# Row maxima two pairs ahead at first, four later; five score banks in the last chunk

**Profiler page.** The page is one execution under the profiler, slowest core; times in us unless marked ns, Lnnn a source line. Parts: engine busy times, 40 slices in busy tenths (PEclk is TensorE's granted clock), DMA queues, the critical chain, the costliest instruction groups (busy, mean ns, idle before and its releaser), DMA issues.

```text
span 602.0 us, 11657 instructions
## 1 busy us (share of the span) xinstructions
PE 558.3 (93%) x4488; PEld 301.6 (50%) x4488; DVE 464.7 (77%) x683; ACT 400.8 (67%) x814; POOL 121.9 (20%) x158
## 2 busy tenths in 40 slices
PE   2788999999999999999999999898999987989996
PEld 0353343344334433433443343356766765968885
DVE  5797997999999999999999994615445558695565
ACT  1326887888888888888888888753556553335441
POOL 5000000000000000000000000402366552177852
PEclk9989999999999999999999999998999999899999
DMA  8864200000122100000000000100050030032101
GB/s 314 216 121 127 79 25 25 25 26 26 34 52 69 44 1 1 1 2 2 1 2 2 1 1 1 36 2 17 19 175 28 10 105 2 1 97 88 50 5 35
DMA packets 19482, 28.09 MB, mean 47 GB/s; under 512 B 5570, under 2 KB 13316, under 8 KB 18404
## 3 DMA queue, kind: packets, MB, share of 16 engines
q1 hardware_dynamic: 19428, 27.35, 16.1%
HBM read 20.78 MB, written 0.52 MB: 35 GB/s over the span
## 4 chain that ended last, share of the span: by engine, by line
PE 73%; DVE 19%; ACT 3%; issue 3%; DMA 2%; SPq 0%; DVEq 0%
PE bank L658 23%; PE bank L669 19%; DVE mxp L1232 11%; PE pairS L747 5%; PE pairS L911 5%; PE bank L929 3%; PE pairS L797 3%; PE bank L824 2%; PE bank L911 2%; PE bank L810 2%; DMA ctx<-ctxT 2%; ACT Pb L1024 2%; PE bank L601 2%; PE pairS L677 1%; DVE Pb L1314 1%
## 5 line engine op out<-in xcount | busy, mean ns | idle before, releaser
L1232 DVE TENSOR_REDUCE mxp<-pairS 128x1 f32<-128x1024 f32 x256 | 308.2, 1222 | 20.3 <-PE pairS L652 19.2
L1024 ACT ACTIVATE Pb<-bank 128x512 f32<-128x512 f32 x512 | 278.2, 597 | 47.1 <-PE bank L658 23.8
L658 PE MATMUL bank<-qparts,kparts 64*128 64x512 f32 x512 | 184.2, 447 | 9.2 <-DVE mxp L1232 2.9
L652 PE MATMUL pairS<-kparts,qparts 64*128 64x512 f32 x512 | 183.5, 451 | 4.5 <-DVE mxp L1232 3.4
L669 PE MATMUL bank<-Pb,V 128*32 128x256 f32 x2048 | 160.3, 390 | 1.2 <-ACT accS L1010 1.2
L658 PEld LDWEIGHTS bank<-qparts,kparts 64*128 64x128 f32 x512 | 75.7, 184 | 109.1 <-ACT Pb L1024 59.9
L669 PEld LDWEIGHTS bank<-Pb,V 128*32 128x32 f32 x2048 | 42.0, 108 | 87.6 <-issue 47.2
L652 PEld LDWEIGHTS pairS<-kparts,qparts 64*128 64x128 f32 x512 | 75.4, 186 | 10.1 <-DVE mxp L1232 5.8
L466 POOL CAST mparts<-mneg 128x8 fp32r<-128x8 f32 x16 | 3.1, 196 | 350.3 <-DVE mneg L1240 350.3
L1303 DVE TENSOR_REDUCE smx<-pairS 128x2 f32<-128x512 f32 x32 | 21.8, 687 | 30.5 <-PE pairS L797 30.5
L481 POOL TENSOR_TENSOR Pb<-Pb,srd 128x512 f32<-128x512 f32 x32 | 33.3, 1039 | 56.5 <-DVE srd L1308 56.1
(11 more groups left out here) (187 smaller groups left out, 705.3 us busy)
## 6 DMA issues: line engine op xcount, KB each, us to landing
ctx<-ctxT SPq DMA_DIRECT2D x4, 2048.0 KB, 10.7
wU<-w_up SPq DMA_DIRECT2D x18, 256.0 KB, 2.9
wD<-w_down SPq DMA_DIRECT2D x18, 128.0 KB, 2.4
wA<-w_qk SPq DMA_DIRECT2D x8, 256.0 KB, 2.7
qparts<-qh SPq DMA_DIRECT2D x120, 16.0 KB, 1.8
wO<-w_out SPq DMA_DIRECT2D x8, 128.0 KB, 2.1
kparts<-kvh SPq DMA_DIRECT2D x32, 32.0 KB, 2.0
wV<-w_v SPq DMA_DIRECT2D x2, 512.0 KB, 4.5
```

Of the source, the lines that this page charges most:

```text
L652: last = mm(dst[:, i * 512:(i + 1) * 512], qparts[rows, at:at + P], kparts[c // NCH][rows, k:k + 512], start=True, stop=True)
L658: mm(dst[:], kparts[g // NCH][rows, s * P:(s + 1) * P], qparts[rows, g * CW:(g + 1) * CW], start=True, stop=True).then_inc(exp_filled, 1)
L1024: A(PT[:, s % 8, :], src, ACT.Exp, scale=1.0 / np.sqrt(XD)).then_inc(exp_free, 1)
L1232: nc.vector.reduce_max(mxp[:, c % 2 * NBLK + blk, kp:kp + 1], pairS[n % 2][:], AX).then_inc(max_free, 1)
```

**Timings so far.**

| | us |
|---|---|
| median of 3 runs | 604.72 (599.29 to 612.7) |
| profiled execution, its time | 603.77 |
| its span in the trace | 602.0 |
| PE (TensorE) busy | 558.3 (93%) |
| DVE (VectorE) busy | 464.7 (77%) |
| ACT (ScalarE) busy | 400.8 (67%) |
| POOL (GpSimd) busy | 121.9 (20%) |
| DVE, maxima of the pairs (L1232), x256 | 308.2, 1222 ns each |
| ACT, exponentials (L1024), x512 | 278.2, 597 ns each |
| PE, scores (L658), x512 | 184.2, 447 ns each |
| PE, scores for the maxima (L652), x512 | 183.5, 451 ns each |
| PE, product with the values (L669), x2048 | 160.3, 390 ns each |

**Task.**

```python
def _L0_xattn_ref(q, kv, mem, w_q, w_kv, w_concat):      # kv and mem are both ctx_1024
    c = jnp.concatenate([mem, kv], axis=1)
    qh = (q @ w_q).reshape(B, L, N_HEAD, D_HEAD).transpose(0, 2, 1, 3)
    kvp = c @ w_kv
    k, v = (kvp[..., :D_HEAD], kvp[..., D_HEAD:])
    attn_score = jnp.einsum('bhid,bjd->bhij', qh, k) / np.sqrt(D_HEAD)
    attn_prob = jax.nn.softmax(attn_score, axis=-1)
    out = jnp.einsum('bhij,bjd->bhid', attn_prob, v)
    out = out.transpose(0, 2, 1, 3).reshape(B, L, D)
    return out @ w_concat

x = x + _L0_xattn_ref(_layernorm(x, axis=-1), ctx_1024, ctx_1024, ...)
x = x + _L0_attn_ref(_layernorm(x, axis=-1), ...)
x = x + _L0_ffn_ref(_layernorm(x, axis=-1), ...)
```

**Modification.** In the prologue only two pairs of the second chunk are made, not four. The maxima then run two pairs ahead; one more pair is made by itself ahead of step 6 of the second chunk, and one more in the third chunk, after which they run four ahead as before. In the last chunk the scores go round five banks instead of three, the two added ones being the pair that holds no other work; the sums of the chunk before go to the second half of `OFF`; the output product of batch 0, its norm and its transposes come at later steps; both sides of the product with the values follow each other every fourth step instead of every second. Behind the last step a product for the values of the self attention comes ahead of its first queries and keys.

```diff
-LEAD = NBLK + 1
+LEAD = 2
+ONE_MORE_AT = ((1, 6), (2, 6))
...
-       ("max", 1, 0, 0), ("max", 1, 0, 1), ("max", 1, 0, 2), ("qT", 1, 1), ("max", 1, 0, 3),
+       ("max", 1, 0, 0), ("max", 1, 0, 1), ("qT", 1, 1), 
        ("rows", 0)]
...
-AHEAD_OF = [(c, blk, kp) for c in range(1, NCHUNK) for blk in range(NBLK) for kp in range(NPAIR_K)][NPAIR_K:]
+AHEAD_OF = [(c, blk, kp) for c in range(1, NCHUNK) for blk in range(NBLK) for kp in range(NPAIR_K)][LEAD:]
...
 def pair_at(g, s):
 
-    n = (g * KT + s) // 2
+    n = (g * KT + s) // 2 + sum(at <= (g, s) for at in ONE_MORE_AT)
     return AHEAD_OF[n] if n < len(AHEAD_OF) else None
+
+
+def one_more(g, s):
+
+    return AHEAD_OF[(g * KT + s) // 2 + ONE_MORE_AT.index((g, s))]
...
+LAST_RING = 5
+CLOSE_AT, MEAN_AT, PARTS_AT = 2, 13, 25
...
+        max_pair_of_sums = MAX_TURN["sums", NCHUNK - 2] % 2
+        LAST = [EXP[(EXP_TURN["s", NCHUNK - 1, 0] + i) % 3] for i in range(3)] + [
+            pairS[max_pair_of_sums][:, i * 512:(i + 1) * 512] for i in range(2)]
...
+            def last_bank(s):
+
+                if s < 3:
+                    return exp_bank(("s", NCHUNK - 1, s))
+                if s < LAST_RING:
+                    pe.wait_ge(max_free, MAX_TURN["sums", NCHUNK - 2])
+                else:
+                    have(("s", NCHUNK - 1, s - LAST_RING))
+                return LAST[s % LAST_RING]
...
+            def max_both(*what):
+                dst = max_ready(*what)
+                for i in range(2):
+                    max_half(*what, i, dst, (FOR_EXP, FOR_MAX)[i])
...
             for g in range(NCHUNK):
                 for s in range(KT):
-                    if s == SUMS_AT and g:
+                    if s == SUMS_AT and 0 < g < NCHUNK - 1:
                         sums(g - 1, max_bank(("sums", g - 1))).then_inc(max_filled, 1)
-                    if s == 2 and g == NCHUNK - 1:
-                        close_T(0)
-                    if s == 8 and g == NCHUNK - 1:
-                        close_product(0)
-                    if s == 20 and g == NCHUNK - 1:
-                        norm_batch_T(3, 0, OFF)
+                    if g == NCHUNK - 1:
+                        if s == CLOSE_AT:
+                            close_T(0)
+                        if s == SUMS_AT:
+                            sums(g - 1, OFF[:, 512:1024]).then_inc(max_filled, 1)
+                        if s == MEAN_AT - 1:
+                            pe.wait_ge(max_free, len(MAX_TURN))
+                            close_product(0)
+                        if s == PARTS_AT - 1:
+                            norm_batch_T(3, 0, OFF)
...
+                    if (g, s) in ONE_MORE_AT:
+                        max_both(*one_more(g, s))
...
-                        here, there = exp_bank(("s", g, s)), exp_bank(("s", g, s + 1))
+                        here, there = last_bank(s), last_bank(s + 1)
...
-                    for side in (APART if g == NCHUNK - 1 else SIDES_AT[s // 4]).get(s % 4, ()):
+                    for side in (AT_ONCE if g == NCHUNK - 1 else SIDES_AT[s // 4]).get(s % 4, ()):
...
-            pe.wait_ge(max_free, len(MAX_TURN))
             pe.wait_ge(xl_done, 1)
+            values(("v", 0, 0), SB[0])
+            have(("s", G - 1, 28))
             rows_of(0, 0, PJ[0][:, first], first, q_ps)
+            have(("s", G - 1, 29))
             rows_of(0, 1, PJ[1][:, first], first, k_ps)
-            values(("v", 0, 0), SB[0])
...
@@ VectorE, last chunk @@
-                    if s == 2 and g == NCHUNK - 1:
+                    if s == CLOSE_AT and g == NCHUNK - 1:
                         oT_move()
                         for i in range(2):
                             high(wAh[i], wA[i], wA_in[i], wA_hi)
+                    if s == MEAN_AT and g == NCHUNK - 1:
                         close(0)
                         for i in range(2):
                             high(wVh[i], wV[i], wV_in[i], wV_hi)
-                    if s == 20 and g == NCHUNK - 1:
+                    if s == PARTS_AT and g == NCHUNK - 1:
                         x_parts(OFF[:, 0:512])
```

More of the change, by code:

```diff
@@ L104, in turns @@
                 exp_turn[what] = len(exp_turn)
+            if (g, s) in ONE_MORE_AT:
+                max_turn[("max", *one_more(g, s))] = len(max_turn)
             exp_turn["s", g, s] = len(exp_turn)
@@ L698, in _ @@
             pe.wait_ge(ident_done, 1)
+            def max_both(*what):
+                dst = max_ready(*what)
+                for i in range(2):
+                    max_half(*what, i, dst, (FOR_EXP, FOR_MAX)[i])
             for what in PRO:
                 if what[0] == "max":
-                    dst = max_ready(*what[1:])
-                    for i in range(2):
-                        max_half(*what[1:], i, dst, (FOR_EXP, FOR_MAX)[i])
+                    max_both(*what[1:])
                 else:
@@ L965, in filled @@
                 act.wait_ge(exp_filled, n + 1)
+                if what[0] == "s" and what[1] == NCHUNK - 1:
+                    return LAST[what[2] % LAST_RING][:]
                 return EXP[n % 3][:]
@@ L1284, in _ @@
                         dve.wait_ge(max_filled, n + 1)
-                        sums_rows(g - 1, pairS[n % 2], max_free)
+                        sums_rows(g - 1, OFF[:, 512:1024] if g == NCHUNK - 1 else pairS[n % 2], max_free)
                     for what in BETWEEN.get((g, s), ()):
@@ L1288, in _ @@
                             low_part(what)
+                    if (g, s) in ONE_MORE_AT:
+                        row_max(*one_more(g, s))
                     if s % 2 == 0 and pair_at(g, s):
```

**Effect.** Change in run time: -0.55%.

The changed kernel took 600.68 us (median of 20 runs, 596.4 to 607.36), the kernel before 604.08 us (median of 20 runs, 599.29 to 612.7). The ratio is 0.9945 with a 95% interval from 0.9922 to 0.9968: 3.3 us less, clear of the noise and well within 2%. Ratios and intervals leave out the executions in a slower state that every kernel shows at times, while the medians count them. The profiled execution took 600.61 us with a span of 598.8 us, against 603.77 and 602.0.

What follows compares the result with a forecast made beforehand. VectorE's reductions bound the middle of the cross attention, ScalarE's exponentials and TensorE with three banks its last chunk. About 0.3 us net at the start plus 2.7 made 3.0 off 604.7: 601.6 us, between 596 and 607.

Steps and rivals of the forecast that it cites:

- Term 1: Start of the cross attention: without two more pairs made first, placing the first maxima can start 1.9 us earlier.
- Term 2: Second and third chunk: each lone pair, partly filling VectorE's idle time, costs 0.8 us, 1.6 in all.
- Term 3: Last chunk: two more banks shorten ScalarE's 2.24 us idle time and close 0.16 us gaps, gaining about 2.7 us.
- The way to the other side: Lone pairs stall TensorE; later output product delays split weights, a 2 to 3 us wait behind the last chunk: 606 us.

**Why the prediction was right, and where its steps were off.**

The prediction was 601.6 us between 596 and 607, about 3.0 us less than the 604.7 us then known, and no more than 2% either way. It was right: the kernel took 600.68 us, a ratio of 0.9945 (0.9922 to 0.9968), some 3.3 us less. Two of its terms were mis-sized, in opposite directions (0.9 us too good at the start, 1.1 us too little in the last chunk), and nearly cancelled. That the sum came so close is luck; that the last chunk carries the gain is not.

**The main cause** of the gain is the last chunk: from the placing of the last maxima to the last accumulator's copy it took 29.24 us before and 25.39 us after, both at the full granted clock. With this part of the change alone the stage took 25.40 us and the kernel 600.78 us, as much as with the whole change, though the interval of its ratio (0.993 to 1.0004) just reaches 1, so the stage is the firmer of the two. It takes two things together. With five banks but the sides apart the stage took 27.83 us, with both sides at once but three banks 30.85 us, and with neither of them 29.20 us. The reason is a race between two engines. For four steps ScalarE needs 1.92 us when the scores are there (eight exponentials began 0.48 us apart). TensorE takes 2.00 us for them when the two sides of the product are made apart, and 1.66 us when they follow each other, so only then can it get ahead and fill five banks.

**Term 1, the start gains 1.9 us.** The prediction read that TensorE placed the first maxima 2 to 3 us late, because it made two more pairs first. That was so: from the first complete maxima to the first scores it took 4.99 us before and 2.83 us after, 2.2 us less.

**Term 2, the two pairs come back for 0.8 us each.** Mis-sized. The prediction reckoned that the 1.2 us of each lone pair, made by itself in the second and third chunk, would partly fill VectorE's idle time around the sums. They cost 1.55 and 1.13 us. The idle times were no reserve: VectorE waits there for TensorE, which is making the sums or placing the maxima, and it still waited (0.77 us where it was 0.50, 0.24 where it was 0.21). A pair put in elsewhere doesn't reach such a gap. So the start lost about 0.6 us where a gain of 0.3 was forecast. With the maxima's part alone the kernel took 605.27 us, a ratio of 1.0028 (0.9997 to 1.0059): no gain.

**Term 3, the last chunk gains 2.7 us.** The mechanism was half of the right one, and the term too small by 1.1 us. The forecast had two banks carrying two more exponentials over each interruption by other work of TensorE, and the small gaps of 0.16 us in each quad (four steps) closing. With five banks and the sides apart, which is that mechanism alone, the stage got only 1.4 us shorter (29.20 to 27.83), and ScalarE's wait behind the output product stayed as it was (1.83 us with three banks, 1.84 with five). With the whole change it fell from 2.24 to 1.52 us, not by most of it: 0.7 us where about 1.6 was reckoned. The small gaps were worth more than the 1.1 us put on them. The prediction took 0.57 us for an exponential, from four in 2.27 us, but those four held short waits for scores: in such a group the third began 1.19 us after the first, not 0.96. At 0.48 us each an undisturbed quad came down from 2.43 us to 1.92, 0.5 us and not 0.16. The prediction left out that both sides of the product now follow each other. TensorE then changes between scores and product half as often, and regains 0.26 us on ScalarE in each quad instead of losing 0.08; the deeper ring is what lets it run ahead.

**The way to the other side.** It was feared that the lone pairs stall TensorE for a whole reduction and that the later output product delays the split weights of the values. The first came close to true (1.55 us for one pair). The second did not happen: TensorE began the values' product of the self attention at 391.08 us, right behind its last step of the chunk, while GpSimd had made the first half of the split weights from 386.66 us on in 2.76 us.

**What stays open.** The ratios of the two parts alone, 1.0028 for the maxima and 0.9967 (0.993 to 1.0004) for the last chunk, multiply to 0.9995, not 0.9945. Their intervals are each some 0.003 to 0.004 to either side, so this doesn't speak against the sum of the stages, but the times don't show that the parts add up; only the stages do. The medians of the last chunk alone and of the whole change are 0.1 us apart, in two series of runs. The gain of 2.2 us at the start rests on one profile of the changed kernel, as the one with the maxima alone ran its start at a lower granted clock. The stretch without the change is firmer: it took 4.99 us in the kernel before and 5.05 us in the kernel with three banks and both sides at once, whose start is the same and ran at the full granted clock. That the 0.34 us a quad lie in the change-overs is read from the rows of two kernels, not tested by a run of its own.

**What to carry to other kernels.**

When one engine feeds another through a ring of buffers, two numbers decide: how far it can run ahead, and how fast it regains its lead after other work. Here TensorE took 2.00 us for work that ScalarE used up in 1.92, and could not get ahead; at 1.66 us it could. A deeper ring gave 1.4 us and longer bursts lost 1.65 us alone, and both together gave 3.8, so try them together before either is thrown away. Read the pace of the fed engine from a stretch in which it never waits, start to start, and not from a group of rows that holds short waits (0.48 us and not 0.57 here). Work that is moved into a stage where one engine reduces without a break costs about its whole length (1.55 and 1.13 us for 1.2 us here), also where the profile shows that engine idle for a moment: ask first what ends the idle time.

**What the runs showed of the hardware.**

Change-overs of TensorE between scores (64 by 128 parts of the array) and products (128 by 32 parts) are dear: four steps take TensorE 2.00 us with two pairs of them and 1.66 us with one, 0.34 us for each pair that falls away. The weight loads wait 0.41 us in one direction and 0.25 us in the other, in part behind matmuls that still run.

ScalarE starts the next exponential of 128x512 out of the score banks 0.48 us after the last, while each one's row says 0.60 us: the rows overlap, and a group's length divided by its count says little of the pace.

The granted clock fell at places where the instructions had not changed, in some executions and not in others. Behind the last cross attention TensorE idles about 1.7 us for a layer norm, and the second set of attention scores then took 1.13 us in four of the profiles above (the kernel before, the last chunk's part alone, both kernels with three banks) and 2.08 us in three (the whole change, the maxima's part alone, five banks with the sides apart). The last chunk's part alone, windows (us, busy time of PE, PEld, DVE, ACT and POOL, granted clock, DMA) behind that layer norm, where the granted clock stayed up:

```profile
412.00:415.00 3.00, 2.38 (x21) 2.19 (x21) 1.29 (x3) 1.10 (x2) 0.35 (x1) 1.00 0.00 0
415.00:418.00 3.00, 3.00 (x17) 2.25 (x14) 1.46 (x3) 1.60 (x5) 1.28 (x2) 1.00 0.26 87
```

and the whole change, where it went down to 1.2 GHz:

```profile
411.00:414.00 3.00, 2.38 (x11) 1.44 (x9) 0.48 (x1) 0.63 (x1) 1.27 (x1) 0.50 0.00 0
414.00:417.00 3.00, 3.00 (x11) 2.37 (x10) 1.45 (x3) 1.42 (x5) 0.81 (x1) 0.68 0.35 87
```

From the first set of attention scores to the third it was 20.04 us in the first and 22.83 us in the second, 2.8 us for the same work; the kernel before, with a shorter stretch at the lower clock, lies between with 21.38 us. That is nearly the size of the effect under study, so the spans of two single profiles couldn't have decided it, while stages at the full clock repeated to a few hundredths of a microsecond.
